# Vision tower: key masks of the second attention on ScalarE, its values in full tiles, block results copied by ScalarE

## What was changed

The masks go from GpSimd to ScalarE: the half of the heads picks 64 of the 128 partitions, of queries and keys alike, so that four masks do for eight heads, and a head's mask is the scale of an activation. All eight images are written at once, the 64 token keys by `split` and the 15 compressed ones straight from PSUM. The values are made for two images at a time (128 tokens), the compressed ones for four images, padded to 32 rows each. The copy of a narrowed block goes from VectorE to ScalarE. The order of the work changes on every engine; the bias of the shared experts is kept once and broadcast in the matmul.

```diff
@@ lists of ORDER: an excerpt
 act=
-        att.1 pool.0.0 att.2 lift.0 pool.0.2 lift.1 widen.0 widen.1 lift.2 att.3 pre.2 lift.3 pool.0.3 widen.2
-        inner.1.0 lift.4 gate pre.5 att.6 widen.3 pool.1.0 pre.6 pre.7 lift.5 inner.1.1 pool.1.2 lift.6 widen.4
+        inner.0.1 lift.0 pool.0.2 lift.1 att.1 widen.0 lift.2 widen.1 lift.3 narrow.0 att.2 pool.0.3 lift.4 pre.2
+        widen.2 lift.5 narrow.1 att.3 lift.6 gate narrow.2 pre.5 inner.1.0 pre.6 pre.7 split att.6 widen.3
...
 pool=
-        scatter.7' gather.0 gather.1 gather.2 gather.3 add.0.0 gather.4 add.0.1 gather.5 gather.6 gather.7
-        add.0.2 add.0.3 att.0 pre.1 add.1.0 add.1.1 pre.3 pre.4 pre.6 add.1.2 add.1.3 pre.7 score.2 score.4
-        add.2.0 add.2.1 add.2.2 add.2.3 att.9 add.3.0 add.3.1 add.3.2 add.3.3 scatter.0 post.1 scatter.1 post.2
+        scatter.7' gather.0 gather.1 gather.2 add.0.0 add.0.1 gather.3 gather.4 gather.5 gather.6 gather.7 att.0
+        add.0.2 add.0.3 pre.1 pre.3 add.1.0 add.1.1 pre.4 add.1.2 add.1.3 add.2.0 add.2.1 att.9 add.2.2 add.2.3
+        add.3.0 add.3.1 add.3.2 add.3.3 scatter.0 scatter.1 post.1 post.2 scatter.2 scatter.3 scatter.4 scatter.5
...
@@ TensorE: values
-                    for m in range(4):
-                        im = 4 * half + m
-                        nc.tensor.matmul(bank[0:L, m * C:(m + 1) * C], x3t[:, im * L:(im + 1) * L], second["v"][:],
-                                         start=True, stop=True)
-                        mm = nc.tensor.matmul(bank[L:LK, m * C:(m + 1) * C], xc[:, im, :], second["vc"][:],
-                                              start=True, stop=True)
+                        for t in range(T):
+                            mm = nc.tensor.matmul(b1[:, t * C:(t + 1) * C], x3t[:, t * P:(t + 1) * P], second["v"][:],
+                                                  start=True, stop=True)
...
+                        for k in range(2):
+                            mm = nc.tensor.matmul(b0[:, k * C:(k + 1) * C],
+                                                  xc[:, 4 * k:4 * k + 4, :].rearrange("p i w -> p (i w)"), second["vc"][:],
+                                                  start=True, stop=True)
@@ TensorE: scores
-                            q3[:, tok:tok + L], keys_h[:, t % 2, im, half * HH:(half + 1) * HH, :],
+                            q3[rows, tok:tok + L], keys_h[rows, :, 2 * t + im, :],
@@ ScalarE
+                elif kind == "narrow":
...
+                    nc.scalar.activation(ys[:, k, :], hid_bank[(NS * FC + j) % 2][:, 0:P], ACT.Copy).then_inc(out_ready, 1)
...
-                    nc.scalar.activation(keys[:, :, L:LK], b0[:, 0:GI * LC].rearrange("p (i w) -> p i w", i=GI),
-                                         ACT.Copy).then_inc(kc_ready, 1)
+                    for r in range(HH):
+                        ins = nc.scalar.activation(keys_h[:, r, :, L:LK], b0[:, 0:GI * LC].rearrange("p (i w) -> p i w", i=GI),
+                                                   ACT.Copy, scale=heads[:, r:r + 1])
+                    ins.then_inc(kc_ready, 1)
+                elif kind == "split":
...
+                    for r in range(HH):
+                        ins = nc.scalar.activation(keys_h[:, r, :, 0:L], keys, ACT.Copy, scale=heads[:, r:r + 1])
+                    ins.then_inc(keys_ready, 1)
...
-                    nc.scalar.activation(values[0:LK, 4 * half:4 * half + 4, :, 0:HD].rearrange("p i h d -> p (i h) d"),
-                                         sec_bank[1 - half][0:LK, :].rearrange("p (m d) -> p m d", d=HD), ACT.Copy).then_inc(v_ready, 1)
+                        for im in range(2):
+                            ins = nc.scalar.activation(values[0:L, im:GI:2, :, 0:HD],
+                                                       b1[im * L:(im + 1) * L].rearrange("p (t h d) -> p t h d", t=T, d=HD),
+                                                       ACT.Copy)
...
+                        for im in range(4):
+                            ins = nc.scalar.activation(values[L:LK, im:GI:4, :, 0:HD],
+                                                       b0[im * 2 * LCP:im * 2 * LCP + LC, 0:2 * C]
+                                                       .rearrange("p (k h d) -> p k h d", k=2, d=HD), ACT.Copy)
@@ VectorE
-                elif kind == "narrow":
...
-                    nc.vector.tensor_copy(ys[:, k, :], hid_bank[(NS * FC + j) % 2][:, 0:P]).then_inc(out_ready, 1)
@@ GpSimd
-                    for im in range(2):
-                        four = [P, HEADS, LK]
-                        ins = nc.gpsimd.tensor_tensor(keys_h[:, t % 2, im],
-                                                      keys[:, 2 * t + im, :].unsqueeze(1).to_broadcast(four),
-                                                      heads[:].unsqueeze(2).to_broadcast(four), ALU.mult)
-                    ins.then_inc(keys_ready, 1)
```

More of the change, by code:

```diff
@@ L35 @@
 LK = L + LC
+LCP = 16
 HH = HEADS // 2
@@ L50 @@
                 gate="ffn", load="tok", keep="set", gather="sec", mix="sec", pre="sec",
-                score="sec", exp="sec", turn="sec", value="sec", post="sec", weights="set")
+                score="sec", exp="sec", turn="sec", value="sec", post="sec", split="sec", weights="set")
 ORDER = dict(
     sp="""
-        store.9' load.0.0 store.11' load.0.1 store.12' store.10' store.13' store.14' rows.0 rows.1 load.1.0
-        load.1.1 load.2.0 store.0 store.3 load.2.1 store.1 rows.2 store.5 load.3.0 store.2 load.3.1 store.4
@@ L60 @@
-        store.6 store.8 store.7 keep.0""",
+        store.6' store.7' store.4' store.9' store.10' store.8' load.0.0 store.13' store.11' store.12' store.14'
+        load.0.1 rows.1 rows.0 load.1.0 load.1.1 store.1 rows.2 load.2.0 store.0 store.2 load.2.1 store.3
+        load.3.0 load.3.1 store.5 keep.0""",
     pe="""
-        up.0 up.1 table up.2 down.0 up.3 down.1 up.4 up.5 down.2 out' up.6 down.3 down.4 pool.0.0 pool.0.1
-        pool.0.2 up.7 down.5 down.6 att.1 down.7 att.2 lift.0 pool.0.3 lift.1 widen.0 widen.1 lift.2 att.3
@@ L64 @@
[L64 to L68, removed]
@@ L69 @@
-        turn.7 widen.10 lift.12 value.6 widen.11 lift.13 value.7 narrow.10 pool.3.0 att.12 post.0 narrow.11
-        post.1 widen.12 lift.14 pool.3.1 widen.13 narrow.12 pool.3.2 widen.14 pool.3.3 narrow.13 narrow.14 post.3
+        up.0 up.1 table up.2 up.3 down.0 down.1 down.2 up.4 down.3 up.5 out' up.6 down.4 down.5 up.7 pool.0.0
+        pool.0.1 down.6 down.7 pool.0.2 lift.0 att.1 lift.1 widen.0 lift.2 widen.1 att.2 narrow.0 lift.3 pool.0.3
+        lift.4 widen.2 pre.2 narrow.1 pre.3 lift.5 att.3 lift.6 narrow.2 pre.4 att.4 pre.5 pre.6 lift.7 pre.7
@@ new lines @@
+        widen.3 pool.1.0 pool.1.1 widen.4 pool.1.2 score.0 score.1 att.7 score.2 score.3 narrow.3 score.4
+        pool.1.3 score.5 widen.5 narrow.4 score.6 score.7 lift.8 att.8 widen.6 narrow.5 turn.0 widen.7 turn.1
+        pool.2.0 lift.9 value.0 pool.2.1 narrow.6 turn.2 lift.10 pool.2.2 att.10 widen.8 value.1 turn.3 value.2
+        narrow.7 turn.4 pool.2.3 value.3 lift.11 widen.9 turn.5 value.4 narrow.8 turn.6 value.5 att.11 widen.10
+        turn.7 lift.12 narrow.9 value.6 narrow.10 value.7 widen.11 att.12 lift.13 post.0 widen.12 pool.3.0 post.1
@@ L71 @@
+        narrow.11 pool.3.1 pool.3.2 narrow.12 lift.14 widen.13 widen.14 pool.3.3 narrow.13 post.3 narrow.14
         post.4 post.5""",
     act="""
-        hidden.0 table hidden.1 hidden.2 hidden.3 hidden.4 inner.0.0 hidden.5 out' hidden.6 inner.0.1 hidden.7
-        att.1 pool.0.0 att.2 lift.0 pool.0.2 lift.1 widen.0 widen.1 lift.2 att.3 pre.2 lift.3 pool.0.3 widen.2
-        inner.1.0 lift.4 gate pre.5 att.6 widen.3 pool.1.0 pre.6 pre.7 lift.5 inner.1.1 pool.1.2 lift.6 widen.4
-        widen.5 pool.1.3 att.7 lift.7 exp inner.2.0 lift.8 turn.0 widen.6 turn.1 pool.2.0 widen.7 inner.2.1
@@ L77 @@
[L77 to L80, removed]
-    dve="""
[L82 to L90, removed]
@@ L91 @@
-    pool="""
-        scatter.7' gather.0 gather.1 gather.2 gather.3 add.0.0 gather.4 add.0.1 gather.5 gather.6 gather.7
-        add.0.2 add.0.3 att.0 pre.1 add.1.0 add.1.1 pre.3 pre.4 pre.6 add.1.2 add.1.3 pre.7 score.2 score.4
-        add.2.0 add.2.1 add.2.2 add.2.3 att.9 add.3.0 add.3.1 add.3.2 add.3.3 scatter.0 post.1 scatter.1 post.2
-        scatter.2 scatter.3 scatter.4 scatter.5 scatter.6 weights.0 weights.1 weights.2 weights.3 weights.4
-        weights.5 weights.6 weights.7 weights.8 weights.9""")
+        hidden.0 hidden.1 table hidden.2 hidden.3 inner.0.0 hidden.4 out' hidden.5 hidden.6 hidden.7 pool.0.0
@@ new lines @@
+        narrow.9 inner.3.0 lift.12 narrow.10 widen.11 post.0 widen.12 narrow.11 pool.3.0 lift.13 pool.3.2
+        inner.3.1 narrow.12 lift.14 widen.13 widen.14 pool.3.3 narrow.13 post.3 narrow.14 post.4 post.5 weights.0
+        weights.1 weights.2 weights.3 weights.4 weights.5 weights.6 weights.7 weights.8 weights.9""",
+    dve="""
```

(93 more changed lines are left out.)

38 lines of the change are left out of this document (20 added, 18 removed).

## The program it belongs to

```python
# first layer, experts (top 2 of 8, gathered in blocks of 128 rows in the kernel)
hr = gelu(einsum('td,efd->etf', t, rw1) + rb1)
oe = einsum('etf,edf->etd', hr, rw2) + rb2
routed = einsum('etd,te->td', oe, cw)
...
# second layer: k, v of 64 tokens; k_c, v_c of 15 compressed entries, 8 heads of 16
q, k, v = heads(x @ wq.T), heads(x @ wk.T), heads(x @ wv.T)
q, k = _apply_rope(q, cos, sin), _apply_rope(k, cos, sin)
x_c = einsum('bwrd,r->bwd', windows, gate_w)
k_c, v_c = x_c @ wk_c.T, x_c @ wv_c.T
attn = softmax(concatenate([q k_c / 4 (masked), q k / 4 (masked), sink]))
out = attn[:, :15] v_c + attn[:, 15:79] v
```

## The kernel as it stood

| | |
|---|---|
| median of three runs | 2063.84 us (2058.97 to 2075.73) |
| the profiled execution | 2071.78 us, span 2070.0 us |
| PE busy (matmuls) | 1745.7 us, 84% |
| PEld busy (weight loads, overlap PE) | 1352.3 us, 65% |
| DVE busy | 1268.4 us, 61% |
| ACT busy | 948.9 us, 46% |
| POOL busy | 950.9 us, 46% |
| chain that ended last | PE 65%, POOL 10%, issue 9%, DMA 7%, DVE 4%, ACT 2% |

### Profiler output for the unedited kernel

One profiled execution on the slowest core, in us unless ns is written; L12 is line 12 of the kernel. 1 busy time (PEld: TensorE's weight loads), 2 busy tenths in 40 slices (PEclk: granted clock), 3 DMA queues, 4 the chain that ended last, 5 costly groups with the idle time before them and its releaser, 6 DMA issues.

```text
span 2070.0 us, 47437 instructions
## 1 busy us (share of the span) xinstructions
PE 1745.7 (84%) x15216; PEld 1352.3 (65%) x15216; DVE 1268.4 (61%) x3484; ACT 948.9 (46%) x2291; POOL 950.9 (46%) x770
## 2 busy tenths in 40 slices
PE   1454879989897989899897989899897989998956
PEld 1443766868676776768676776768675776866644
DVE  2566456757675766767575766767675756753432
ACT  0122534546463645456363635445463635553522
POOL 1224245454556555464456464464445554533222
PEclk9999988989999999999898989999998989999986
DMA  6647454544544444545445444544445444301000
GB/s 245 243 163 255 179 201 167 194 154 152 203 183 168 181 168 175 199 148 192 157 178 204 181 155 155 211 158 172 165 168 209 179 136 170 131 20 50 17 26 6
DMA packets 109170, 332.08 MB, mean 160 GB/s; under 512 B 13662, under 2 KB 87585, under 8 KB 92412
## 3 DMA queue, kind: packets, MB, share of 16 engines
q1 hardware_dynamic: 86416, 300.90, 39.5%
q0 software_dynamic: 8992, 19.42, 2.9%
q10 hardware_dynamic: 13516, 8.51, 1.4%
HBM read 299.48 MB, written 29.29 MB: 159 GB/s over the span
## 4 chain that ended last, share of the span: by engine, by line
PE 65%; POOL 10%; issue 9%; DMA 7%; DVE 4%; ACT 2%; ACTq 1%; SPq 1%; POOLq 0%; DVEq 0%
PE hid_bank L598 11%; PE pool_bank L452 6%; DMA outs_d<-ys 5%; PE pool_bank L457 5%; POOL yg L1357 5%; PE sec_bank L654 4%; PE hid_bank L583 4%; PE sec_bank L674 4%; PE hid_bank L582 3%; PE sec_bank L665 3%; POOL xbuf L1346 3%; PE hid_bank L584 2%; PE sec_bank L617 2%; PE sec_bank L634 2%; PE down_bank L543 2%
## 5 line engine op out<-in xcount | busy, mean ns | idle before, releaser
L1346 POOL TENSOR_TENSOR xbuf<-xbuf 128x512 f32<-128x512 f32 x256 | 330.1, 1289 | 528.3 <-DVE xbuf L1039 518.5
L850 ACT ACTIVATE hid<-hid_bank,bias_t 128x128 f32<-128x128 f32 x960 | 273.7, 371 | 122.3 <-PE hid_bank L584 116.4
L598 PE MATMUL hid_bank<-w_s,hid 128*128 x1920 | 291.3, 297 | 0.0
L598 PEld LDWEIGHTS hid_bank<-w_s,hid 128*128 128x128 f32 x1920 | 243.8, 199 | 16.7
L1039 DVE TENSOR_TENSOR xbuf<-xbuf 128x1536 f32<-128x1536 f32 x128 | 236.7, 1849 | 25.9 <-DMA xbuf<-in_x 25.9
L582 PE MATMUL hid_bank<-xt,w_b 128*128 128x128 bf16 x960 | 201.3, 230 | 33.8 <-issue 18.4
L1060 DVE SCALAR_TENSOR_TENSOR taps<-pooled_s,tapw,taps 128x256 f32<-128x256 f32 (+1 forms) x416 | 210.0, 505 | 29.9 <-issue 21.6
L1043 DVE TENSOR_TENSOR xbuf<-xbuf 128x512 bf16<-128x512 f32 x128 | 90.3, 706 | 213.5 <-ACT xbuf L764 213.4
L1384 POOL TENSOR_TENSOR keys_h<-keys,heads 128x632 f32<-128x632 f32 x128 | 198.6, 1578 | 18.1 <-PE sec_bank L654 15.6
L1200 DVE COPY ys<-hid_bank 128x128 f32<-128x128 f32 x240 | 68.8, 287 | 219.0 <-PE hid_bank L598 192.8
L583 PE MATMUL hid_bank<-xt,w_b 128*128 128x128 bf16 x960 | 202.9, 230 | 0.1
(11 more groups left out here) (213 smaller groups left out, 3443.7 us busy)
## 6 DMA issues: line engine op xcount, KB each, us to landing
xbuf<-in_x SPq DMA_DIRECT2D x128, 2048.0 KB
rows_s<-rows_d SPq DMA_DIRECT2D x48, 320.0 KB, 8.9
outs_d<-ys SPq DMA_DIRECT2D x240, 64.0 KB
out<-h ACTq DMA_DIRECT2D x16, 256.0 KB
w_s<-in_w ACTq DMA_DIRECT2D x1, 2560.0 KB
hid<-in_w POOLq DMA_DIRECT2D x10, 256.0 KB, 3.7
rows_d<-x2r,spot_i POOLq DMA_INDIRECT x128
yg<-outs_d,spot_i POOLq DMA_INDIRECT x128
```

The source lines that it names most:

```text
L598: mm = nc.tensor.matmul(hid_bank[n % 2][:, 0:P], hid[:, n % RING, q * P:(q + 1) * P], w_q, start=False, stop=q == FC - 1)
L850: ins = nc.scalar.activation(hid[:, n % RING, cols], hid_bank[n % 2][:, cols], ACT.Gelu, bias=bias_t[:, q, j:j + 1])
L1346: nc.gpsimd.tensor_tensor(v[:, :, 1, :], v[:, :, 1, :], v[:, :, 2 * k + 3, :], ALU.add) \
```

## Measured

The edit saved 3.9% of the run time.

The kernel after takes 1987.9 us (median of four runs, 1980.26 to 1997.44), the one before 2069.78 us beside it: a ratio of 0.9611, with a 95% interval of 0.9546 to 0.9677, or 82 us less. The forecast was 2012 us.

A forecast was written before the change was run, and what follows sets the result against it. The prediction took TensorE to bound the steady passes: 2064 us, less 61 for full value tiles over 16 groups, plus 9 for waits from moved work, gives 2012 us, range 1972 to 2062.

The forecast's parts named there:

- TensorE bounds the passes: Steady passes: matmuls fill 105.25 of 116.5 us, so a change pays by TensorE time removed and holes closed.
- Full tiles save 3.8 us a pass, 61 us in all: Value matmuls on TensorE: six full ones, about 1.7 us, replace sixteen small ones, 5.54 us, over 16 groups.
- The moves are off the bounding engine and cancel, with a loss of 9 us: Masks and copies moved between GpSimd, VectorE and ScalarE act only through waits, which cancel but for some 9 us in all.
- GpSimd gets to the pooling's additions earlier: GpSimd reaches the pooling additions earlier, which may close some TensorE holes; no separate size given.
- GpSimd's relief: GpSimd loses eight masks of 1.65 us each, 13 us a pass.
- The strongest way to the other side: Fifteen blocks' banks wait 0.4 us more each for ScalarE's copy: 6 us of holes a pass, near 2100 us.
- Costs on ScalarE: ScalarE gains block copies (5.5 us), key masks (2.4), compressed-key masks (1), value copies (1.5): about 10.5 us a pass.

## Review

### Why the forecast had the direction and the range, and not the source of the gain

The kernel got faster, from 2069.78 to 1987.9 us, inside the range given (1972 to 2062 us), and by 82 us where 52 were forecast. The parts are not what the forecast said, and that the sum fell into the range is in part luck: it gave the value tiles some 29 us too much and the rest some 59 us too little, and the two errors cancel in part. **About 50 of the 82 us come from the new order together with the moved work, and about 32 from the full value tiles**: with the small value matmuls put back into the kernel after, it took 2026.32 us (0.9759 of before). In the old order neither the tiles nor the moves pay: the old kernel with full tiles took 2148.11 us (1.0348), the moved work and full tiles in the old order 2334.51 us (1.1227). (A pass below is the work on one group, and its times are means of eight.)

- **TensorE bounds the passes.** This held. A pass fell from 115.55 to 109.03 us, 5.08 of it in TensorE's busy time, although ScalarE's rose by 7.5 us (467.15 to 527.50 in eight passes).
- **Full tiles save 3.8 us a pass, 61 us in all.** Six value matmuls over full tiles replace sixteen small ones. The saving at the spot is right: 5.54 us became 1.84, so 3.7. What the pass keeps of it was mis-sized: undone within the kernel after, the tiles were worth 1.95 us a pass (110.98 against 109.03), as PE was busy only 2.74 us longer and 0.79 us of holes closed. The step that failed is to add the spot's saving to the end whole. It holds only if TensorE has other ready work behind. In the old order it has none: there the small matmuls covered the time until VectorE's copy of a block, and with full tiles TensorE waits 2.31 us for it.
- **The moves are off the bounding engine and cancel, with a loss of 9 us.** The masks of the keys went from GpSimd to ScalarE, the copies of blocks from VectorE to ScalarE, and the forecast let the holes that this opens and closes cancel; the new order had no term of its own. This step failed, by some 59 us: order and moves together brought a gain of 50. With small value matmuls in both, and as many of them, a pass went from 115.55 to 110.98 us: 2.24 us of holes closed (10.27 to 8.03) and TensorE's own busy time fell by 2.33 us (105.28 to 102.95). Of the holes, those at the turn of a pass shrank, where TensorE waited for the new group's h and x (31.8 us in eight passes, now 14.4). They remain when the moved work runs in the old order (31.4 us), so the new order closes them. The forecast did name a way, that GpSimd gets to the pooling's additions earlier; but it is the order, with the additions ahead of gathers, and not GpSimd's relief that the runs show. The busy time fell with as many matmuls because the granted clock stood lower less often (0.97 in the mean against 0.93): the 512 matmuls into `down_bank` with the weights `w_s`, which the change leaves alone, took 277 ns in the mean, and 294 before.
- **A hole can cost more than its length.** The forecast priced waits by their length alone. With the masks of the token keys put back on GpSimd, TensorE waited 1.4 us for them once a pass, yet a pass took 9.40 us longer than in the kernel after (2110.82 us in all), 8.35 of them in PE's busy time, with the granted clock at 0.50 behind the wait. With one block's narrowing moved ahead of four scores, a wait of 4 us made a pass 14.71 us longer (2180.67 us in all). So one piece of work in a wrong place, though it is off the bounding engine, can cost more than the whole gain. The Trainium skill, in "TensorE: Matmul & The Clock Gate", section "HAM oscillation — how this bites in real kernels", tells of the same failure with DMA waits, where each wait sends the clock down and the work behind it starts cold. The traces agree for waits on ScalarE, VectorE and GpSimd: 0.50 behind each of the three, after holes of 4.0, 2.3 and 1.4 us, and 1.00 through the same stretch of a pass of the kernel after.
- **The strongest way to the other side**, a block's bank held back by ScalarE's copy between gelus, at 6 us a pass: it did not come. TensorE waits 1.8 us for such copies in eight passes. What costs is another place of the same queue: with the narrowing moved ahead of the scores, TensorE waits 4.04 us for one gelu, which starts at 712.60 us behind the masks (from 707.19), the exponentials and a table load, and a pass takes 14.71 us more. The table at the head of the same page of the Trainium skill, "TensorE: Matmul & The Clock Gate", calls ScalarE's queue a strict FIFO; the trace agrees, as these run one behind the other in the order of the list.
- **Costs on ScalarE** were set at 10.5 us a pass and measured 7.5; 1.3 of the difference are the fifteen copies of blocks, which take 0.280 us each and not 0.37. GpSimd's relief was set at 13 us and measured 13.5. What counts is where this work stands in an engine's order: the masks alone, back on GpSimd at 5.79 us in place of 2.56, cost 9.40 us a pass through one wait.

What stays open: the share of the order alone. With the copies of blocks back on VectorE the kernel takes 2.1% more than after, with the token keys' masks back on GpSimd 5.7%, but both in the new order, which is fitted to the work where after has it. The old kernel in an order as well fitted to it was not tried. Giving the old order the new stretch around the values won 4.2% back (2334.51 to 2235.75 us) and no more, so the 50 us can't be put down to one place. Nor do the runs say how much of the lower busy time hangs on closed holes.

### What to carry to other kernels

Shortening a piece on the bounding engine pays only if what follows it is ready earlier as well: look in the trace at which inputs of the next pieces become ready, and on which in-order queue, before counting the saving. In a kernel whose order is fixed by lists, change work and order together, and try the change with the order fitted; the part alone can point the wrong way (here +3.5% for a part that is worth -1.5% in place). Price a wait of TensorE by its own length and by what the work behind it takes at the granted clock.

### What the runs showed that was not expected

- Behind a hole of 1.4 to 4 us TensorE worked on at 0.50 for long, with its busy time at 3.91 to 4.00 us in every full window of 4.00 (in windows of 1 us: mostly 14 us with full tiles alone, 14 to 27 with the masks on GpSimd, 24 to 27 with the narrowing moved). In the kernel after the clock stands lower for some 8 us a pass in all, against some 15 in before, most of it around the turns of the pass and never for more than about 10 us on end.
- In before the clock also fell where TensorE had next to no hole, among transposes and value products of 17 columns. The last two windows here:

```profile
725.40:729.40 4.00, 4.00 (x52) 3.45 (x49) 3.63 (x8) 3.35 (x10) 0.30 (x1) 1.00 0.97 398
729.40:733.40 4.00, 4.00 (x41) 3.62 (x41) 3.30 (x16) 1.28 (x3) 2.23 (x2) 0.82 0.19 57
733.40:737.40 4.00, 3.69 (x46) 3.13 (x44) 3.05 (x10) 2.01 (x6) 0.00 (x0) 0.75 0.06 16
```

  It does so in seven of eight passes, for 3 to 10 us; in after the clock does not fall in this part of any of the eight. So a part of the clock that after wins back lies behind next to no hole. What set this off was not tried.
- VectorE lost 4.3 us of copies a pass and yet was busy longer (622.47 to 641.77 us in eight passes): its normalizations of 128 x 128 went from a mean of 354 to 518 ns, its steps of the convolution of 128 x 256 from 491 to 532. With the moved work in the old order they took 355 and 485 ns, so it comes with the new order, which sets them beside other work; what slows them there no run told.
